# A selective-scan layer with a mixture of experts: a new order of TensorE's and ScalarE's work, and the skip term by transposes

## What was changed

In each unit `y_sum` now stands before `make_ub`. Pieces of the preparation move between units: TensorE makes dt, B and C, and z one unit earlier, both convolutions in units 6, 7, 9 and 10 (the first half into CB instead of PJ), the output projection in 11 and 12. ScalarE reads most of these banks about four units after TensorE's slot, the turned u in the next batch's first units; both SiLUs stand together at unit 14, and the norm of two batches before at unit 10. VectorE's log steps and delta and GpSimd's u move one unit earlier. The skip term x_conv * D was a matmul of `xc` with a diagonal matrix of D; now ScalarE multiplies `xc` by D (`skip`) and TensorE adds it by transposes against `ident`. At the start only the first two batches of xT are loaded ahead of the clearing of the diagonals; the others follow it, and the clearing of the sorted rows is issued near the end of the first batch.

```diff
 KR = P // RT
 
 
-PE_DT = 1
-PE_BC = 2
-PE_Z0 = 4
-PE_BTOK = 5
-PE_Z1 = 6
-PE_OUT = 10
-PE_CONV0 = 9
+PE_DT = 0
+PE_BC = 1
+PE_Z0 = 3
+PE_BTOK = 4
+PE_Z1 = 5
+PE_CONV0 = 6
+PE_CONV1 = 9
+PE_OUT = 11
 PE_UT0 = 12
 PE_UT1 = 13
-PE_CONV1 = 14
-ACT_SILU = 1
-ACT_NORM = 2
-ACT_DT = 3
-ACT_Y = 4
-ACT_EXP = 4
+ACT_UT = 0
+ACT_SKIP = 2
+ACT_DT = 4
+ACT_EXP = 5
 ACT_BC = 5
 ACT_SQ = 6
-ACT_BTOK = 7
+ACT_Y = 6
 ACT_Z0 = 7
-ACT_SQ3 = 7
+ACT_BTOK = 8
+ACT_SQ3 = 8
 ACT_Z1 = 9
+ACT_NORM = 10
 ACT_CONV0 = 11
-ACT_UT = 14
+ACT_SILU = 14
 GATE_AT = 8
-DVE_LOG = 5
-DVE_DELTA = 9
+DVE_LOG = 4
+DVE_DELTA = 8
 DVE_RES = 12
-DVE_STAT = 12
-POOL_U = 9
+DVE_STAT = 13
+POOL_U = 8
 POOL_NORM = 14
 SP_B_OUT = 4
 SP_DIAG0 = 5
...
         tri = sb("tri", [P, P], BF16)
         ones = sb("ones", [P, P], BF16)
         x1T = cx
+        skip_of = lambda b: sq[:, 1, :, :] if b.last else cx[:, :, :]
         key8 = sb("key8", [P, NT, NE])
         lgt = sb("lgt", [P, NT, NE])
         m1 = sb("m1", [P, NT])
...
         s_wcp = sem("wconv_product")
         s_wcc = sem("wconv_copied")
         s_A = sem("A_made")
-        s_xT = [sem(f"xT_in{i}") for i in range(2)]
+        s_xT = [sem(f"xT_in{i}") for i in range(3)]
         s_xt = [sem(f"xtok_in{i}") for i in range(2)]
         s_conv = sem("conv_ready")
         s_cx = sem("conv_copied")
...
                              (wout[:, :, :], woutT), (wr_sb[:, :], wr)):
                 sp.dma_start(dst, src).then_inc(s_w, 16)
 
-            sp.dma_start(xTs[:, 1:, KC - 1:KC - 1 + L], xT[:, 1:, :]).then_inc(s_xT[1], 16)
-            sp.wait_ge(s_zs, 1)
-            sp.dma_start(xs_d.rearrange("(j p) c -> p j c", p=P),
-                         zero[:, :].unsqueeze(1).to_broadcast([P, RINGS * RING, XW])).then_inc(s_zf, 16)
+            sp.dma_start(xTs[:, 1, KC - 1:KC - 1 + L], xT[:, 1, :]).then_inc(s_xT[1], 16)
+
+            def clear_sorted():
+
+                sp.wait_ge(s_zs, 1)
+                sp.dma_start(xs_d.rearrange("(j p) c -> p j c", p=P),
+                             zero[:, :].unsqueeze(1).to_broadcast([P, RINGS * RING, XW])).then_inc(s_zf, 16)
 
             def clear_diagonals():
...
                              .to_broadcast([P, 2 * L])).then_inc(s_C[p % NCB], 16)
 
             clear_diagonals()
+            sp.dma_start(xTs[:, 2:, KC - 1:KC - 1 + L], xT[:, 2:, :]).then_inc(s_xT[2], 16)
             load_tokens(Batch(0, 0))
             first = Batch(0, 0)
             c_out(first)
...
                         diag_in(nb, 0)
                     if p == SP_XTOK:
                         load_tokens(nb)
+                        if b.first:
+                            clear_sorted()
 
             def last_body(b):
                 for p in range(NU // 2):
...
                 h = i % 2
                 if i < NH:
                     wait(pe, s_yc, NH * (b.n - 1) + h + 1)
+                    pe.wait_ge(s_xd, NH * b.n + h + 1)
                     for j in range(TT):
-                        nc.tensor.matmul(Y[:, h, j * P:(j + 1) * P], xc[:, b.par, h, j * P:(j + 1) * P],
-                                         diagd[:, h, :], start=(j == 0), stop=False)
+                        nc.tensor.matmul(Y[:, h, j * P:(j + 1) * P], skip_of(b)[:, h, j * P:(j + 1) * P],
+                                         ident[:, :], is_transpose=True, start=(j == 0), stop=False)
                 pe.wait_ge(s_hc, b.unit(i) + 1)
                 for a in range(2):
                     for j in range(TT):
...
                 g, stage = divmod(step, 3)
                 if 0 <= g < EG and stage == 0:
                     if g == 0:
-                        pe.wait_ge(s_zr, 2 * B)
+                        pe.wait_ge(s_utc, NH * (B - 1) + 1)
                     turn_tokens(g, PJ)
                 if 0 <= g < EG and stage == 2:
                     if g == 0:
...
                         pe.wait_ge(s_h, 2 * b.unit(GATE_AT))
                         turn_y(b.step(-1), 1 - b.buffer(GATE_AT))
                     y_sum(b, i - YLAG)
-                if i + 1 < NU:
-                    make_ub(b, i + 1)
-                elif more:
-                    make_ub(b.step(1), 0)
                 if i >= YLAG:
                     if i != GATE_AT:
                         y_sum(b, i - YLAG)
                 elif not b.first:
                     y_sum(b.step(-1), i - YLAG + NU)
+                if i + 1 < NU:
+                    make_ub(b, i + 1)
+                elif more:
+                    make_ub(b.step(1), 0)
 
             def body(b):
                 nb, n2 = b.step(1), b.step(2)
...
                     if i == PE_Z1:
                         pe.wait_ge(s_zr, 2 * nb.n + 1)
                         z(nb, 1, PJ[:, :])
+                    if i in (PE_CONV0, PE_CONV0 + 1) and b.has_two_more:
+                        if i == PE_CONV0:
+                            if b.first:
+                                pe.wait_ge(s_xT[2], 16)
+                            pe.wait_ge(s_btc, nb.n + 1)
+                        conv(n2, 0, [2 * (i - PE_CONV0), 2 * (i - PE_CONV0) + 1], CB[:, :])
+                    if i in (PE_CONV1, PE_CONV1 + 1) and b.has_two_more:
+                        if i == PE_CONV1:
+                            pe.wait_ge(s_zr, 2 * nb.n + 2)
+                        conv(n2, 1, [2 * (i - PE_CONV1), 2 * (i - PE_CONV1) + 1], PJ[:, :])
                     if i in (PE_OUT, PE_OUT + 1) and not b.first:
                         if i == PE_OUT:
-                            pe.wait_ge(s_btc, nb.n + 1)
+                            if b.has_two_more:
+                                pe.wait_ge(s_cx, 2 * n2.n + 1)
+                            else:
+                                pe.wait_ge(s_btc, nb.n + 1)
                         out_proj(b.step(-1), CB, [2 * (i - PE_OUT), 2 * (i - PE_OUT) + 1])
-                    if i in (PE_CONV0, PE_CONV0 + 1) and b.has_two_more:
-                        if i == PE_CONV0:
-                            pe.wait_ge(s_zr, 2 * nb.n + 2)
-                        conv(n2, 0, [2 * (i - PE_CONV0), 2 * (i - PE_CONV0) + 1], PJ[:, :])
                     if i == PE_UT0:
                         if b.has_two_more:
-                            pe.wait_ge(s_cx, 2 * n2.n + 1)
+                            pe.wait_ge(s_cx, 2 * n2.n + 2)
                         else:
                             pe.wait_ge(s_zr, 2 * nb.n + 2)
                         turn_u(nb, 0, PJ)
                     if i == PE_UT1:
-                        pe.wait_ge(s_btc, nb.n + 1)
+                        if b.first:
+                            pe.wait_ge(s_cx, 2 * n2.n + 1)
                         wait(pe, s_oa, b.n)
                         turn_u(nb, 1, CB)
-                    if i in (PE_CONV1, PE_CONV1 + 1) and b.has_two_more:
-                        if i == PE_CONV1:
-                            pe.wait_ge(s_utc, NH * nb.n + 1)
-                        conv(n2, 1, [2 * (i - PE_CONV1), 2 * (i - PE_CONV1) + 1], PJ[:, :])
                     if b.before_last:
                         for h in range(2):
                             early_routing(2 * i + h - TURN)
...
             act.wait_ge(s_id, 2)
             nc.scalar.activation(one_silu[:, :], ident[:, 0:1], ACT.Silu)
             act.wait_ge(s_w, 144)
-            act.wait_ge(s_prep, 5)
+            act.wait_ge(s_prep, 3)
 
             def copy_conv(b, h, bank=PJ[:, :]):
                 act.wait_ge(s_conv, 2 * b.n + h + 1)
                 nc.scalar.activation(cx[:, h, :], bank, ACT.Identity, bias=cb[:, h:h + 1]).then_inc(s_cx, 1)
+
+            def skip(b):
+
+                act.wait_ge(s_xc, B if b.last else b.n + 2)
+                for h in range(NH):
+                    nc.scalar.activation(skip_of(b)[:, h, :], xc[:, b.par, h, :], ACT.Identity,
+                                         scale=dsk[:, h:h + 1]).then_inc(s_xd, 1)
 
             def silu_x(b):
                 act.wait_ge(s_cx, 2 * b.n + 2)
...
             nc.scalar.copy(zraw[:, 0, :], PJ[:, :]).then_inc(s_zr, 1)
             copy_conv(first.step(1), 0, ub_bank(1, 1))
 
+            def u_in(b, h):
+                copy_u(b, h, (PJ, CB)[h][:, :])
+
             def body(b):
                 nb, n2 = b.step(1), b.step(2)
                 for i in range(NU):
                     decay(b, i)
-                    if b.first and i == 0:
+                    if b.first and i == ACT_UT:
                         copy_u(b, 0, CB[:, :])
                         copy_u(b, 1, ub_bank(1, 0))
-                    if i == ACT_SILU:
+                    if not b.first and i in (ACT_UT, ACT_UT + 1):
+                        u_in(b, i - ACT_UT)
+                    if b.first and i == ACT_UT + 1:
                         copy_conv(nb, 1)
                         silu_x(nb)
                         silu_z(b)
-                    if i == ACT_NORM and b.has_two_before:
-                        normalize(b.step(-2))
+                    if i == ACT_SKIP:
+                        skip(b)
```

(35 more changed lines are left out.)

## The program it belongs to

```python
xz = x @ W_in.T                                   # 128 -> 2 * 256
x_in, z = jnp.split(xz, 2, axis=-1)
x_conv = silu(conv(x_in, 4 taps, per channel) + conv_b)
ssm_in = x_conv @ W_xproj.T                       # dt (1), B (16), C (16)
delta = softplus(dt_raw @ W_dt.T + b_dt)
deltaA, deltaB_u = exp(delta * A), delta * B * x_conv      # 256 channels, 16 states
h = deltaA * h + deltaB_u                         # a scan over 512 steps
y = (sum over the states of h * C) + x_conv * D
out = (y * silu(z)) @ W_out.T
```

## The kernel as it stood

| | |
|---|---|
| time, median of three runs | 636.3 us (634.96 to 636.48) |
| the profiled execution's own time | 635.04 us |
| span of the profiled execution | 633.3 us |
| TensorE (PE) busy | 531.3 us, 84% |
| VectorE (DVE) busy | 450.0 us, 71% |
| GpSimd (POOL) busy | 441.6 us, 70% |
| ScalarE (ACT) busy | 378.7 us, 60% |
| mean granted TensorE clock | 0.929 |

### One profiled run, no edit

How to read it: one execution, slowest core, us unless ns; L and a number is a source line. 1 busy time by engine, 2 the same in 40 slices (tenths; PEclk the granted TensorE clock), 3 DMA queues, 4 the chain that set the end, 5 groups by cost and what they waited for, 6 DMA issues and landing times.

```text
span 633.3 us, 13210 instructions
## 1 busy us (share of the span) xinstructions
PE 531.3 (84%) x4587; PEld 425.9 (67%) x4588; DVE 450.0 (71%) x711; ACT 378.7 (60%) x609; POOL 441.6 (70%) x299
## 2 busy tenths in 40 slices
PE   7769899899989988998999899797978620899990
PEld 4246676777767676776767676686967510799990
DVE  2337976997799599869968986999788450266662
ACT  2877558936955893596579359847440111677750
POOL 1006896878669777866976786697658677188884
PEclk9978899999999999999999999989979655799996
DMA  7964433234243323334242334325114111222210
GB/s 201 264 232 186 138 116 134 72 134 150 102 138 114 138 72 134 118 134 138 92 159 72 134 100 150 132 91 167 67 67 167 34 46 50 48 73 72 66 47 6
DMA packets 38326, 72.11 MB, mean 114 GB/s; under 512 B 13422, under 2 KB 24050, under 8 KB 35968
## 3 DMA queue, kind: packets, MB, share of 16 engines
q1 hardware_dynamic: 36000, 67.13, 32.6%
q0 software_dynamic: 2272, 4.24, 2.1%
HBM read 61.84 MB, written 9.97 MB: 113 GB/s over the span
## 4 chain that ended last, share of the span: by engine, by line
PE 32%; issue 19%; ACT 15%; DVE 14%; POOL 10%; SPq 4%; DMA 3%; DVEq 1%; ACTq 1%; POOLq 0%
PE UB L578 10%; PE Y L592 8%; DVE hs L1088 8%; POOL out_dram L1445 6%; PE PJ L513 5%; ACT da L880 5%; DVE sq L1071 4%; POOL sorted_tokens L1434 3%; SPq L402 2%; PE CB L558 2%; DMA B_diagonals<-sz 2%; ACT x L892 2%; ACT ex L834 1%; ACT relu L836 1%; ACT L880 1%
## 5 line engine op out<-in xcount | busy, mean ns | idle before, releaser
L1373 POOL TENSOR_TENSOR hc<-hs,csb 128x1024 f32<-128x1024 f32 x128 | 314.8, 2467 | 142.9 <-DVE hs L1088 84.2
L1088 DVE TENSOR_TENSOR_SCAN hs<-da,UB 128x512 f32<-128x512 f32 x256 | 294.7, 1202 | 78.5 <-ACT da L880 39.9
L578 PEld LDWEIGHTS UB<-diagb,uT 64*128 64x128 f32 x2048 | 132.0, 192 | 81.8 <-DVE hs L1088 45.1
L578 PE MATMUL UB<-diagb,uT 64*128 64x128 f32 x2048 | 156.7, 293 | 30.2 <-DVE hs L1088 24.4
L880 ACT ACTIVATE da<-delta,A 128x512 f32<-128x512 f32 x256 | 166.5, 713 | 13.8 <-DVE hs L1088 12.5
L592 PE MATMUL Y<-ident,hc 128*128 128x128 f32 x1024 | 139.7, 281 | 3.4 <-POOL hc L1373 3.4
L592 PEld LDWEIGHTS Y<-ident,hc 128*128 128x128 f32 x1024 | 112.4, 142 | 17.0 <-POOL hc L1373 3.9
L815 ACT ACTIVATE cx<-PJ,cb 128x512 f32<-128x512 f32 x14 | 9.6, 687 | 89.5 <-PE PJ L513 89.5
L513 PE MATMUL PJ<-x,wconv 128*128 (+1 forms) x112 | 55.5, 622 | 2.7 <-ACT zraw L915 2.7
L1445 POOL DMA_INDIRECT out_dram<-hs,num x39 | 40.3, 1033 | 10.9 <-issue 9.0
L1310 DVE SCALAR_TENSOR_TENSOR hs<-Y,hs 128x128 f32<-128x128 f32 x39 | 13.7, 351 | 47.5 <-PE Y L778 39.9
(11 more groups left out here) (177 smaller groups left out, 543.3 us busy)
## 6 DMA issues: line engine op xcount, KB each, us to landing
csb<-C_rows SPq DMA_DIRECT2D x64, 512.0 KB, 3.7
diagb<-B_diagonals SPq DMA_DIRECT2D x16, 1024.0 KB, 6.5
sorted_tokens<-zero SPq DMA_DIRECT2D x1, 2600.0 KB, 21.5
hs<-sorted_tokens SPq DMA_DIRECT2D x40, 65.0 KB, 1.8
B_diagonals<-sz SPq DMA_DIRECT2D x2, 1024.0 KB, 17.1
xtok<-in_x SPq DMA_DIRECT2D x8, 256.0 KB, 4.1
w_sb<-in_w SPq DMA_DIRECT2D x1, 2048.0 KB, 14.3
diagb<-in_w SPq DMA_DIRECT2D x1, 2048.0 KB, 7.8
```

The costliest lines, as they stand in the source:

```text
L578: last = nc.tensor.matmul(token_rows(b.buffer(i), r, j), uT[rows, b.par, j, h, :], diagb[rows, g, j, :, at:at + 2], start=True, stop=True)
L1088: nc.vector.tensor_tensor_scan(hs[:, i % NB4, a, :], da[:, i % NB4, a, :], UB[b.buffer(i)][:, :, :, a].rearrange("p j t -> p (j t)"), 0.0, ...
L1373: nc.gpsimd.tensor_tensor(hc[:, i % NB4, :, :], hs[:, i % NB4, :, :], csb[:, p % NCB, :, :], ALU.mult).then_inc(s_hc, 1)
```

## Expected

The prediction took TensorE to set the pace in the steady part, with about 3.8 us idle in a 55.9 us batch. From 636.3 us it took 15 us for batches and 4.5 us for the start: about 617 us, range 606 to 629.

## On the chip

The edit saved 0.67% of the run time.

The changed kernel takes 631.6 us (median of twelve runs, 629.5 to 635.0) against 636.5 us before: ratio 0.9933, 95% interval 0.9918 to 0.9949. It is faster, by 4.9 us; 617 us was predicted, range 606 to 629.

A forecast was written before the change was run, and what follows sets the result against it.

The forecast's parts named there:

- a batch is worth 2.2 to 2.5 us: Steady batches: 2.2 to 2.5 us of TensorE's 3.8 us idle time in a 55.9 us batch would be won back.
- the skip term takes almost no work from TensorE: Skip matmuls in each batch: eight at 288 ns each become transposes at about 279 ns, so TensorE's work hardly changes.
- the sum: Whole kernel: 636.3 us less 15 us for the batches and 4.5 us for the start, about 617 us.
- three reasons: Steady batches: state sums before the scan wait, last log step off the gate, ScalarE ahead of scans; 2.2 to 2.5 us.
- multiplying by 6.5 batches: Whole run: the 2.2 to 2.5 us won per batch, over about 6.5 batches, makes 15 us.
- strongest way to a slower time: First batch: 2600 KB clear starves GpSimd some 10 us, B*u reaches scans 0.9 us later; about 642 us; slower: 0.09.
- the start: Kernel start: two large transfers move behind the clearing of the diagonals, so the first B*u comes 4.5 us earlier.
- the first term: Batches' part of the sum: 15 us from about 6.5 batches at 2.2 to 2.5 us each.

## Looking back

### Why the prediction was wrong

**The cause of the result.** The change made four of eight batches (counted from 0) faster, by 2.6 to 4.5 us each, and brought the first scan forward by 6.5 us, 19.1 us together. It lost 14.7 us of that in the four other batches; what is left is 4.4 us. Three of the losses were removed by a run, wholly or in part. TensorE runs batches 2 to 5 as a loop of two passes. Its jump back, at the start of batch 4, was hidden behind queued matmuls and now stands open: with TensorE's program written out, batch 4 fell from 61.8 to 53.2 us, while the same edit left the kernel before at 55.9 us in that batch. The clear of 2600 KB stood ahead of the rows of C: with the clear cut into eighths and spread over batch 1, that batch fell from 58.0 to 53.6 us. In the last batch ScalarE's copy of y stood behind a copy that waited for TensorE: moved ahead of it, that batch fell from 60.6 to 57.3 us. With all three mended the kernel took 614.8 us.

**Nearly right: a batch is worth 2.2 to 2.5 us.** The prediction read this from TensorE's idle time, 3.8 us in a batch. An undisturbed batch went from 55.9 to 53.2 us, so the gain was 2.7 us. In one such batch TensorE's idle time fell from 3.2 to 1.0 us, which is the 2.2 us of the forecast; the rest is work that it no longer does.

**Wrong in a reading: the skip term takes almost no work from TensorE.** The prediction counted eight skip matmuls in a batch at 288 ns, against eight transposes at about 279 ns. The row that it used has 64 of them and 9.3 us in 4.3 batches: each of the eight calls leaves two rows, 2.3 us in a batch. The transposes leave eight rows and 1.3 us. So 1.0 us of the 2.7 us can come from the skip term, an amount that the sum put at nothing. No run changed it alone.

**Half right: where the rest comes from.** The prediction gave three reasons: the state sum (`y_sum`) ahead of the wait for the scan, a log step moved away from the gate, and ScalarE ahead of the scans. With the state sum put back behind B*u (`make_ub`), ordinary batches took 53.6 us instead of 53.2, so the order brings little there; it does bring 2.8 us in batch 6, and with it undone the kernel took 634.4 us instead of 631.6. What remains is shared by the skip term and the new places of the preparation. The scans' wait for decays, 26.4 us in 240 us before, is gone; the log step and the ScalarE reads were not separated.

**Wrong: multiplying by 6.5 batches.** This step failed. It took one batch of the straight run and counted it for all, which gave 15 us. Batches 2, 3, 5 and 6 gave 12.7 us and the other four lost 14.7 us, so the eight batches together took 2.0 us more. The batch with the jump, the one with the moved transfer and the last one are not copies of the one in the middle, and each needed its own look:

- The loop was in the code, and its taken branch was in the trace of the kernel before: 3.35 us on TensorE's sequencer, with 0.4 us of idle time behind it. The old order had a state sum and half a convolution (about 2.9 us) behind the last wait; the new order leaves nothing but the waiting B*u. The branch then took 4.05 us, TensorE stood still for 6.0 us in front of the next state sum, and its granted clock was at half for 10.2 us, of which it stood for 4.6 us, so the batch lost 8.6 us. The moved convolution matters as much as the order: with the state sum alone put back behind B*u, TensorE still stood for 4.9 us and the batch took 61.0 us. The Trainium skill, "Runtime: NRT & Kernel Launch", section "Instruction fetch mechanics", states that a taken branch to a target outside the window of fetched pages has to fetch it by DMA before execution goes on. The trace agrees: 4.05 us for the taken branch, 0.08 us for the other, and two blocks on the instruction queue in the gap. That the fetch fills the gap is read from these times; that the jump costs the batch 8.6 us is shown by the run without it.
- The prediction named the moved clear as its strongest way to a slower time, with some 10 us of starvation. GpSimd did wait 11.2 us, but four buffers of products stood between it and TensorE, which waited 2.1 us there, and the batch lost 4.4 us. In the other kernels with the same clear, batch 1 took 61.1 to 62.7 us. The rival was real; it belonged in the sum as a term of 4 us or more, not beside it.
- In the last batch the copies of turned tokens kept their units while the copies of y moved behind them, and nothing in the sum looked at that. It cost 3.3 us. The other 0.9 us of this batch's loss is open: the kernel before, too, took 61.0 us there instead of 56.4 in another record, when the clock fell to half behind a longer wait for scans.

**Undersized, in its favour: the start.** It was put at 4.5 us, and the first scan came 6.5 us earlier (37.8 instead of 44.3 us). The first B*u started at 36.6 us, bound by the copy of the turned u as forecast; the kernel before also ran its first B*u at half clock (2.1 us for 16 matmuls that take 1.2 us later on). The 2.1 us that batch 0 took longer are for the most part a half convolution (1.9 us) that used to run behind the first scan of the next batch.

**What was left of the sum.** The kernel with the three losses mended took 614.8 us, close to the forecast 617 us. In its record the eight batches gave about 14 us, against the 15 us of the sum, and the start 6.8 us, against 4.5 us. That the first term came out is in part luck: 6.5 batches at 2.2 to 2.5 us stood for six that gained 1.9 to 2.9 us, the shifted half convolution aside, and two, the first and the last, that gained nothing. The miss of the forecast lies in the losses.

### What to carry to other kernels

Read a steady stage for the worth of one pass, then walk the passes that differ: the first, the last, the one behind a loop's jump, and the ones into which a transfer was moved. When an order is changed, look at what is queued behind the last wait ahead of a branch; a jump that costs nothing now can cost its full length, and the clock after it, once that queue is empty. A large transfer that is moved off one path lands ahead of something else on its queue: cut it, or give it a place where nothing is due. When one kind of instruction replaces another, take its cost from the busy time of the whole row and not from a count of the calls in the code.

### What was not expected of the hardware

- One taken branch on TensorE's sequencer took 3.35 and 4.05 us, against 0.04 to 0.06 us for the same loop's branch on ScalarE, VectorE, GpSimd and SyncE.
- The profile named a GpSimd product as the end of the 5.96 us at the jump, though it had been done for 13 us; with the order in the unit put back, the same gap is labelled issue (4.86 us). Idle time without a cause at a loop's edge is to be held against the sequencer's rows.
- How long the clock stayed down did not follow the length of the wait. Waits of 3.9 and 6.0 us of TensorE went with 10.2 us at a granted clock of 0.50, waits of 5.9 and 6.1 us at the same jump in two other kernels with 6.8 us, a wait of 2.4 us in the kernel before with 3.4 us, and one of 2.1 us with none. The same wait for the rows of C thus cost a batch 4.4 us in one kernel's record and 8.5 us (62.1 against 53.6 us) in another's.
